# Graph gather: half of the sum over high digits moved from VectorE to GpSimd

### What does this kernel compute?

```python
h = (x_flat @ W_gat).reshape(M, HEADS, NUM_EXPERTS)      # M = 2 * 1152 nodes
a_src = (h * att_src).sum(-1)
a_dst = (h * att_dst).sum(-1)
e = leaky_relu(a_src[src] + a_dst[dst], negative_slope=0.2)
e_max = segment_max(e, dst, num_segments=M)
ee = exp(e - e_max[dst])
denom = segment_sum(ee, dst, num_segments=M)
msg = h[src] * (ee / (denom[dst] + 1e-16))[:, :, None]
agg = segment_sum(msg, dst, num_segments=M)
```

### What was edited?

In the first pass over the edges GpSimd adds the upper nine high digits of a masked product onto the lower nine, in place, and VectorE then sums nine values of each row instead of eighteen. There are four product buffers (the space that the scatter's `outer` buffers use later) instead of two, and VectorE's loop takes four groups per turn. The later passes, which a flag skips, keep the sum of eighteen.

```diff
-        product = [Gw[:, s * GF:(s + 1) * GF].rearrange("p (g f t) -> p g f t", g=GRP, t=NT) for s in range(2)]
+        product = outer
...
+        folded = sem("folded")
...
+            def fold(g, u):
+                pool.wait_ge(product_step, 2 * g + 2)
+                nc.gpsimd.tensor_tensor(product[u][:, :, :, 0:NT // 2], product[u][:, :, :, 0:NT // 2], product[u][:, :, :, NT // 2:NT],
+                                        ALU.add).then_inc(folded, 1)
+
+            with pool.Fori(0, GN // 4) as r:
+                for u in range(4):
+                    fold(4 * r + u, u)
...
-                def mask(g, s, first=False):
+                def mask(g, u, first=False):
+
+                    s = u % 2
 
                     hold(dve, gathered, it * GN + g + 1, reg)
                     if not first:
-                        hold(dve, selected, it * GN + g - 1, reg)
+                        hold(dve, selected, it * GN + g - 3, reg)
...
-                def select(g, s):
-
-                    hold(dve, product_step, (it * GN + g) * 2 + 2, reg)
-                    V.reduce_sum(e_val[:, bass.ts(g, GRP), :], product[s], AX.X).then_inc(selected, 1)
-
-                for s in range(2):
-                    mask(s, s, first=not reg)
-                select(0, 0)
-                with dve.Fori(1, GN // 2) as r:
-                    mask(2 * r, 0)
-                    select(2 * r + (-1), 1)
-                    mask(2 * r + 1, 1)
-                    select(2 * r, 0)
-                select(GN - 1, 1)
+                def select(g, u):
+
+                    if reg:
+                        hold(dve, product_step, (it * GN + g) * 2 + 2, reg)
+                        V.reduce_sum(e_val[:, bass.ts(g, GRP), :], product[u], AX.X).then_inc(selected, 1)
+                    else:
+                        dve.wait_ge(folded, g + 1)
+                        V.reduce_sum(e_val[:, bass.ts(g, GRP), :], product[u][:, :, :, 0:NT // 2], AX.X).then_inc(selected, 1)
+
+                for u in range(4):
+                    mask(u, u, first=not reg)
+                    if u:
+                        select(u - 1, u - 1)
+                with dve.Fori(1, GN // 4) as r:
+                    for u in range(4):
+                        mask(4 * r + u, u)
+                        select(4 * r + (u - 1), (u - 1) % 4)
+                select(GN - 1, 3)
```

More of the change, by code:

```diff
@@ L1228, in mask @@
                     rows_of = ps[:, 2 * s:2 * s + GRP, 0:FEAT * NT].rearrange("p g (f t) -> p g f t", t=NT)
-                    V.tensor_tensor(product[s][:, :, 0:16, :], rows_of[:, :, 0:16, :],
+                    V.tensor_tensor(product[u][:, :, 0:16, :], rows_of[:, :, 0:16, :],
                                     src_hi_oh[:, at, :].unsqueeze(2).broadcast_to([P, GRP, 16, NT]), ALU.mult).then_inc(product_step, 1)
-                    V.tensor_tensor(product[s][:, :, 16:FEAT, :], rows_of[:, :, 16:FEAT, :],
+                    V.tensor_tensor(product[u][:, :, 16:FEAT, :], rows_of[:, :, 16:FEAT, :],
```

### What does the profiler show before the change?

One profiled execution on the slowest core, in us unless ns is written; L12 is line 12 of the kernel. 1 busy time (PEld: TensorE's weight loads), 2 busy tenths in 40 slices (PEclk: granted clock), 3 DMA queues, 4 the chain that ended last, 5 costly groups with the idle time before them and its releaser, 6 DMA issues.

```text
span 667.8 us, 7206 instructions
## 1 busy us (share of the span) xinstructions
PE 404.3 (61%) x2268; PEld 233.3 (35%) x2269; DVE 464.5 (70%) x1204; ACT 248.2 (37%) x506; POOL 60.1 (9%) x31
## 2 busy tenths in 40 slices
PE   5793645649020316945045764687368589966997
PEld 3122444223010314323044553454122357755332
DVE  0988977998989876969973899997856356643000
ACT  2001123526540032532012763772344345533654
POOL 0000631110030000002000000552000100000000
PEclk9997555957665565977575998799669679985999
DMA  9800000000000000000000000000000000000001
GB/s 350 360 1 0 1 0 0 1 1 0 0 1 0 0 0 0 1 1 1 0 0 0 1 0 0 0 0 2 1 0 1 0 0 1 1 1 0 1 13 24
DMA packets 7343, 12.83 MB, mean 19 GB/s; under 512 B 4112, under 2 KB 4112, under 8 KB 6928
## 3 DMA queue, kind: packets, MB, share of 16 engines
q1 hardware_dynamic: 7312, 12.45, 5.0%
HBM read 11.84 MB, written 0.59 MB: 19 GB/s over the span
## 4 chain that ended last, share of the span: by engine, by line
PE 36%; DVE 27%; issue 5%; ACT 4%; DVEq 1%; POOL 0%; ACTq 0%; POOLq 0%
PE ps L1481 5%; PE ps L1499 4%; PE ps L1754 4%; DVE SA L1114 4%; PE ps L1868 3%; DVE SA L1237 3%; DVE SA L1115 2%; PE ps L1887 2%; PE ps L1459 2%; DVE SA L1117 2%; PE ps L1665 2%; PE ps L1877 2%; PE ps L1656 1%; DVE st L718 1%; PE ps L1684 1%
## 5 line engine op out<-in xcount | busy, mean ns | idle before, releaser
L456 ACT ACTIVATE G<-ps,weights_sb 128x384 f32<-128x384 f32 x96 | 50.2, 577 | 38.4 <-PE ps L1484 30.1
L1459 PE MATMUL ps<-weights_sb,X 128*128 128x128 f32 x63 | 15.2, 424 | 76.9 <-DVE X L746 76.9
L1481 PE MATMUL ps<-XF,weights_sb 64*128 64x384 f32 x192 | 48.5, 589 | 0.3 <-DVE st L1069 0.3
L1665 PE MATMUL ps<-weights_sb,SA 128*128 128x128 f32 x54 | 11.6, 371 | 56.7 <-DVE SA L1117 56.7
L438 ACT ACTIVATE T<-XC 128x384 f32<-128x384 f32 x27 | 14.0, 521 | 85.5 <-DVE XC L719 85.5
L1499 PE MATMUL ps<-G,weights_sb 128*64 128x384 f32 x192 | 42.4, 521 | 1.7 <-ACT G L456 1.7
L1754 PE MATMUL ps<-G 128*128 128x360 f32 x96 | 34.2, 498 | 12.4 <-POOL G L404 12.3
L1459 PEld LDWEIGHTS ps<-weights_sb,X 128*128 128x128 f32 x63 | 12.5, 224 | 78.3 <-issue 51.1
L1447 DVE TENSOR_TENSOR H<-ps,H 128x384 f32<-128x384 f32 x3 | 1.7, 557 | 50.4 <-PE ps L1506 50.4
L1728 PE MATMUL ps<-parts,ring 128*128 128x72 bf16 (+1 forms) x288 | 27.8, 249 | 13.9 <-DVE G L1231 12.5
L897 DVE TENSOR_TENSOR gam<-gam,digit_values 128x864 bf16<-128x864 bf16 (+1 forms) x30 | 32.8, 1136 | 0.0
(11 more groups left out here) (407 smaller groups left out, 1002.6 us busy)
## 6 DMA issues: line engine op xcount, KB each, us to landing
gam<-gammaT SPq DMA_DIRECT2D x2, 2048.0 KB, 13.3
G<-edges SPq DMA_DIRECT2D x2, 1024.0 KB, 12.0
weights_sb<-weights SPq DMA_DIRECT2D x1, 1385.0 KB, 15.8
weights_sb<-weights SPq DMA_DIRECT2D x1, 955.5 KB, 13.2
weights_sb<-weights SPq DMA_DIRECT2D x1, 900.0 KB, 12.0
weights_sb<-weights SPq DMA_DIRECT2D x1, 867.0 KB, 12.2
out<-H SPq DMA_DIRECT2D x6, 96.0 KB, 1.8
XF<-xT SPq DMA_DIRECT2D x1, 512.0 KB, 4.1
```

The lines of the kernel that those rows point to most:

```text
L456: nc.scalar.activation(held_hidden(n, b), hidden_bank(n, b), func, bias=bias[:, j:j + 1]).then_inc(g_ready[m], 1)
L1459: last = nc.tensor.transpose(ps[:, c, j * P:(j + 1) * P], blk(src, BC * c + j), ident)
L1481: last = MM(hidden_bank(n, b), w(w1, own[b])[:, j * P:(j + 1) * P], XF[own[b], at], start=True, stop=gate is None)
L1665: last = MM(ps[:, c, j * P:(j + 1) * P], x[:, at:at + P], m, start=i == 0, stop=i == len(pairs) - 1)
```

### How fast was the old version?

| | |
|---|---|
| time, median of 3 (lowest to highest) | 669.59 us (669.03 to 669.65) |
| profiled execution, its time / its span | 669.64 us / 667.8 us |
| VectorE busy, share of the span | 464.5 us, 70% |
| TensorE matmuls busy | 404.3 us, 61% |
| ScalarE busy | 248.2 us, 37% |
| GpSimd busy | 60.1 us, 9% |
| mean granted TensorE clock | 0.771 |
| 374 to 382 us (gather): busy TensorE, VectorE, ScalarE, GpSimd | 5.31, 7.22, 5.52, 0.00 us |

### What was predicted before the run?

The prediction took VectorE to bound the gather: 669.6 us, less 9.9 us from 21 shorter turns, plus 0.4 us lost at the end, gave 660.1 us. It predicted 660.5 us, in a range of 656.5 to 666.5.

### Did it help?

Change in run time: -1.4%.

| | before | after |
|---|---|---|
| time, median (lowest to highest), 4 executions each | 669.31 us (668.67 to 669.65) | 659.95 us (658.02 to 661.36) |
| after to before, 95% interval | | 0.9859 (0.9830 to 0.9888) |
| profiled execution, its time / its span | 669.64 / 667.8 us | 658.02 / 656.2 us |
| first mask of the gather starts (line 1229, then 1240) | 367.5 us | 366.2 us |
| one group, from mask to mask, mean of 23 | 1.97 us | 1.47 us |

The kernel is 1.4% faster, some 9.4 us. The profiled execution after is the fastest of its four, so its 11.6 us are more than the median's 9.4. Executions in the chip's slow state, at a lower granted clock, are left out of all times in this text (one of 736.82 us of the kernel with ScalarE's shortened activation, and 688.75 and 793.24 us of the kernel before).

The account below looks back on a forecast made before the run.

Parts of the forecast that it names:

- What bounds the gather: First edge pass: VectorE bounds it at 1.97 us a group; the edge softmax waits, so time saved comes off the kernel.
- The floor: Start of the gather: ScalarE's one-hots of neighbouring groups start 1.48 us apart; the ScalarE and TensorE loop hardly goes faster.
- VectorE's own turn: VectorE in the gather: mask 0.89 us plus halved sum 0.5 us, so 1.4 us a group; 1.5 us expected.
- four buffers take the 0.17 us wait away: VectorE's gather loop: the next mask waits 0.17 us for the older sum with two product buffers; four remove this.
- The fold: GpSimd in the gather: 360 values take about 1.0 us, 1.2 to 1.3 with semaphores, just hidden behind 0.5 + 0.89 us.
- The strongest rival: GpSimd and VectorE slow each other on SBUF: fold 2.1 us, 2.3 us a group, kernel 677 us; slower by over 0.2%: 0.07.
- The end of the gather: After the last group: last fold lies open, about 1.2 us, against two shorter sums saving 0.8 us: 0.4 us lost.
- 21 turns of 0.47 us: Gather turns that VectorE limits: 21 x (1.97 - 1.5) = 9.9 us gained.
- its sum of 660.1 us: Whole kernel: 669.6 - 9.9 + 0.4 = 660.1 us.

### Why was the prediction right in its time, and where its terms were off?

**What bounds the gather.** The prediction said that VectorE set the turn of 1.97 us per group of two slots and that time taken out of it would come off the kernel. That held. The measured cause of the result is the turn: the 24 masks of the gather are 1.47 us apart after the change instead of 1.97, 23 x 0.50 = 11.5 us, and the profiled execution became 11.6 us shorter.

**Which part of the change does it.** Both, and they add up in VectorE's turn. With the second pair of product buffers alone (VectorE still sums eighteen values) the turn was 1.69 us and the kernel took 663.54 us; with the fold alone (two buffers) 1.61 us and 663.53 us; with both 1.47 us and 659.95 us. Against the kernel before they take 0.28 and 0.36 us off a turn, 0.64 together, which would be 1.33 us. The chip gives 1.47.

**The floor.** The prediction took from the start of the stage that ScalarE's one-hots would hardly come closer than 1.48 us. This was its best step: the turn stopped at 1.47 us. The size of it has some luck, as the one-hots next to that pair start 1.37 and 1.44 us apart. Proof from both sides: with the sum cut further, from 0.52 to 0.35 us, the turn stayed at 1.47; with ScalarE's second activation cut from 0.63 to 0.31 us it fell to between 1.31 and 1.33 us in most turns of the middle, about VectorE's own pace, and the kernel to 656.03 us. The waits say that it is a loop and not one engine's load that sets the pace: both engines stand idle for each other once in two groups, ScalarE 0.26 us for the spread and TensorE 0.36 us for the activation, and from 382 to 390 us TensorE is busy 6.91 of 8 us and ScalarE 6.89. Spread, two activations and gather matmuls take 2.92 us one after the other, and TensorE's program has the next spread of a buffer behind the gather matmuls of two groups earlier. The spread's own wait had been met before: for the spread at 389.66 us the activation that frees its buffer had ended at 387.86. So the order of the program closes the loop; whether another order would be faster no run shows.

**VectorE's own turn, mis-sized.** The prediction reckoned 0.89 us for the mask and 0.5 for the sum, 1.4 us. Where no other engine held it up, it measured 1.31 us. The step "four buffers take the 0.17 us wait away" was too small: it took one idle time of the profile for the price of the wait. The mean idle time was 0.20 us (4.3 us in 22 waits), and with the wait gone the next mask also begins before the sum has ended (0.81 us after the start of a sum of 0.89 us), so it was worth 0.28 us. The floor of the other two engines hid this error.

**The fold.** Predicted 1.0 us and just hidden; measured 0.88 us and hidden in 23 of 24 groups. The strongest rival, that GpSimd and VectorE slow each other on SBUF, did not come about: the mask's median is 757 ns before and after, and with the fold left out and nine values summed all the same the turn was also 1.47 us. That run has the other two engines as its limit, so the mask says more: with VectorE as the limit its median was 744 ns without the fold (four buffers alone) and 746 ns beside it (ScalarE's activation shortened). The Trainium skill, SBUF — State Buffer, section "SBUF: two separate sides", gives the condition: VectorE and GpSimd lock each other out only where the VectorE instruction uses a two-port mode or has two inputs in SBUF. Here the mask has one input in PSUM and the sum has only one, and the trace agrees. In the scatter that follows, where VectorE's product does have two SBUF inputs, its duration is 896 ns in the median and 2.11 us at worst beside GpSimd's products, in the kernel before and after; no run isolated why.

**The end of the gather.** The prediction booked 0.4 us lost, for the last fold lies open. It does, by 0.55 us, but the two shorter last sums gave more: from the start of the last mask to the end of the last sum it was 2.58 us before and 2.47 after, 0.1 us gained.

**The sum came out close by errors that cancel.** Predicted was a gain of 9.9 - 0.4 = 9.5 us in the gather; in the traces the gather gained 11.6 us (47.86 us from first mask to end of last sum, then 36.23). The turns were 1.6 us too small in the sum: it reckoned 21 turns of 0.47 us, and 23 turns of 0.50 came; the end was 0.5 us too dear. On the other side 1.3 us were given back after the last sum, for which the prediction had no term. That the median is 0.15 us from its sum of 660.1 us is so in part luck. A further 1.2 us of the profiled execution lies ahead of the first mask. It is not the fold's work: 0.8 of it is there at 251 us already (first matmul of line 1656, later 1671: 251.5 and 250.7 us), over 100 us ahead of the first fold. In the other five kernels the first mask starts between 365.9 and 368.1 us; what moves it was not found. Of the 1.3 us given back 1.0 is in the scatter: from its first to its last weight load 39.0 us before, 40.0 us after. The rows show TensorE's granted clock there, for every microsecond from the first matmul of the scatter, before and then after (busy times; PEclk is the clock, 0.50 being 1.2 GHz and 1.00 being 2.4 GHz):

```profile
423.30:424.30 1.00, 0.97 (x2) 0.71 (x3) 1.00 (x2) 0.94 (x5) 1.00 (x1) 0.50 0.00 0
...
426.30:427.30 1.00, 1.00 (x4) 0.56 (x3) 1.00 (x2) 0.97 (x4) 0.91 (x1) 0.83 0.00 0
427.30:428.30 1.00, 1.00 (x16) 0.71 (x14) 1.00 (x2) 0.67 (x4) 0.52 (x1) 1.00 0.00 0
```

```profile
410.40:411.40 1.00, 0.95 (x2) 0.69 (x3) 1.00 (x2) 0.94 (x5) 1.00 (x1) 0.50 0.00 0
...
413.40:414.40 1.00, 1.00 (x3) 0.52 (x2) 1.00 (x2) 0.97 (x4) 0.88 (x1) 0.50 0.00 0
414.40:415.40 1.00, 1.00 (x8) 0.44 (x7) 1.00 (x2) 0.09 (x1) 0.54 (x1) 0.66 0.00 0
415.40:416.40 1.00, 1.00 (x16) 0.78 (x13) 1.00 (x3) 0.92 (x4) 0.00 (x0) 1.00 0.00 0
```

TensorE comes to the scatter after more than 10 us without work and at 1.2 GHz. Before, the clock rises in the fourth microsecond of the scatter, after in the fifth. With the buffers alone it rose at the end of the third and the scatter took 39.0 us; in the other four kernels it rose in the fifth or sixth and the scatter took 39.9. The link is loose: where the clock rose last, in the sixth (nine values summed, no fold), the scatter took no longer than where it rose in the fifth. That bears on why the buffers alone and the fold alone came out at the same time (663.54 and 663.53 us), though with the fold alone the gather was 1.9 us shorter (39.58 us against 41.53): behind its last sum it gave back 1.8 us, 0.9 of them in the scatter and the rest spread over the stages after it, for a reason that was not found. The Trainium skill, TensorE: Matmul & The Clock Gate, Part 1, says that the moment of the rise depends on where the first matmul lands, and gives 500 ns either way. The traces agree that it varies, but by more: over the seven kernels it rose between the third and the sixth microsecond of the same work. That the low clock is the cause of the 1.0 us is read from the rows and was not tested by itself.

**What stays open.** The four executions after lie between 658.0 and 661.4 us with granted clocks of 0.772 to 0.758, the four before within 1 us; but eight more of the kernel before, taken beside the other kernels, lie between 667.9 and 672.1 us, so such a spread is not the changed kernel's own. Only one of the four after has a trace, the fastest; where the others spend up to 3.3 us more was not seen, nor why their median gained 9.4 us where the rows of the one trace would give 10.3 without its early start.

### What carries over to other kernels?

Before crediting an offload, find the next limit in a stretch where the busy engine is not yet the limit: here the first groups of the stage showed 1.37 to 1.48 us a group, and the full change ended at 1.47. When no engine is the limit by its own work, follow the releasers around until they close: here the loop went over TensorE's program order. Price a wait by the distance between two starts with and without it, not by the idle time shown: the idle time was 0.20 us on the mean and removing the wait was worth 0.28. And test cheap parts first: the second pair of buffers alone took 0.28 us off a turn of which the whole change took 0.50, without any work on another engine.

### What did the runs show of the hardware?

- GpSimd added 360 float values in place in 0.88 us (863 to 891 ns), and took 2.62 us for 1152: 2.2 ns for each further value. The Trainium skill, GPSIMD Engine Reference, section "Elementwise — side-by-side cycle accounting", has about 2.6 cycles a value for two inputs; by that page's 1.2 GHz this is an estimate of 2.17 ns, and the rows agree.
- VectorE's sum of 720, 360 and 200 values took 0.89, 0.52 and 0.35 us: 1.04 ns a value and about 0.14 us besides. The mask behind a sum without a semaphore between them began 0.08 us before the sum had ended; with the semaphore it began 0.16 to 0.24 us after.
- ScalarE's activation of 512 and of 128 columns took 0.63 and 0.31 us: a quarter of the columns took half of the time.
